# Reordering the stack DMAs of an attention kernel, with a semaphore per head

**Profiler page.** The page is one execution under the profiler, slowest core; times in us unless marked ns, Lnnn a source line. Parts: engine busy times, 40 slices in busy tenths (PEclk is TensorE's granted clock), DMA queues, the critical chain, the costliest instruction groups (busy, mean ns, idle before and its releaser), DMA issues.

```text
span 677.6 us, 21209 instructions
## 1 busy us (share of the span) xinstructions
PE 612.9 (90%) x7312; PEld 420.0 (62%) x7312; DVE 594.2 (88%) x1949; ACT 555.5 (82%) x1107; POOL 454.5 (67%) x521
## 2 busy tenths in 40 slices
PE   3368999999999999999999999999999999999784
PEld 1025676667666776677756766677666666667562
DVE  5787999999999999999989999899999989899732
ACT  3238898879988898889988899789988799789771
POOL 3005697758876687658876587658876588667882
PEclk9769999999999999999999999999999999999897
DMA  8432333343234343434334333433343234423200
GB/s 252 96 93 49 87 85 79 84 95 94 66 95 95 78 102 74 96 92 101 77 81 94 80 93 82 94 84 85 87 94 88 71 96 95 95 68 91 49 2 16
DMA packets 67595, 58.27 MB, mean 86 GB/s; under 512 B 8608, under 2 KB 67104, under 8 KB 67488
## 3 DMA queue, kind: packets, MB, share of 16 engines
q1 hardware_dynamic: 67488, 56.91, 35.0%
HBM read 4.32 MB, written 2.10 MB: 9 GB/s over the span
## 4 chain that ended last, share of the span: by engine, by line
DVE 35%; PE 34%; SPq 13%; DMA 8%; issue 8%; POOL 1%; ACT 1%; DVEq 0%; POOLq 0%
DVE approx L625 11%; PE job L722 11%; PE score L722 9%; DMA stack<-qk 8%; PE y L722 6%; PE approx L722 5%; DVE qk L595 5%; SPq L322 4%; SPq L321 4%; DVE y L652 3%; DVE mx L625 3%; DVE v_lo L589 3%; DVE yT L598 3%; DVE mx L632 2%; PE job L757 2%
## 5 line engine op out<-in xcount | busy, mean ns | idle before, releaser
L391 POOL TENSOR_TENSOR p_lo<-p,p_hi 128x512 f16<-128x512 f32 x256 | 305.5, 1195 | 157.3 <-ACT p_hi L477 157.2
L625 DVE CUSTOM_DVE_ANT_0 approx<-approx,maskb 128x512 f32<-128x512 f32 (+3 forms) x512 | 242.8, 507 | 26.9 <-PE approx L722 24.8
L470 ACT ACTIVATE p<-score 128x512 f32<-128x512 f32 x320 | 192.3, 601 | 62.7 <-PE score L722 59.1
L722 PE MATMUL score<-stack 128*128 128x512 f16 (+7 forms) x1024 | 223.7, 302 | 0.5 <-ACT p L470 0.4
L477 ACT ACTIVATE p_hi<-p 128x512 f16<-128x512 f32 x320 | 204.3, 639 | 1.7
L722 PE MATMUL y<-v_hi,p_hi 128*128 128x65 f16 x1280 | 150.6, 195 | 4.3 <-POOL p_lo L391 2.4
L722 PE MATMUL y<-v_lo,p_hi 128*128 128x64 f16 x1280 | 150.7, 194 | 0.0
L722 PE MATMUL y<-v_hi,p_lo 128*128 128x65 f16 x1280 | 150.5, 194 | 0.0
L722 PE MATMUL approx<-stack 128*128 128x512 f16 (+3 forms) x512 | 124.2, 305 | 25.1 <-DMA stack<-qk 20.0
L722 PEld LDWEIGHTS y<-v_hi,p_hi 128*128 128x128 f16 x1280 | 120.6, 98 | 22.5 <-issue 3.2
L722 PEld LDWEIGHTS y<-v_lo,p_hi 128*128 128x128 f16 x1280 | 119.2, 99 | 8.5 <-issue 0.5
(11 more groups left out here) (78 smaller groups left out, 965.9 us busy)
## 6 DMA issues: line engine op xcount, KB each, us to landing
stack<-qk SPq DMA_DIRECT2D x384, 128.0 KB, 2.5
xs<-x_dram SPq DMA_DIRECT2D x8, 256.0 KB, 5.6
out_dram<-res SPq DMA_DIRECT2D x8, 256.0 KB, 2.6
stack<-mrow SPq DMA_DIRECT2D x64, 2.0 KB
w_raw<-wqT_dram SPq DMA_DIRECT2D x1, 512.0 KB, 4.0
w_raw<-wkT_dram SPq DMA_DIRECT2D x1, 512.0 KB, 5.9
w_raw<-wvT_dram SPq DMA_DIRECT2D x1, 512.0 KB, 6.8
w_raw<-wo_dram SPq DMA_DIRECT2D x1, 512.0 KB, 8.1
```

Of the source, the lines that this page charges most:

```text
L391: pool.tensor_tensor(p_lo[:, p % 2, s], p32[:, p % 2, s], p_hi[:, p % 2, s], ALU.subtract).then_inc(p_lo_pool, 1)
L470: nc.scalar.activation(p32[:, p % 2, c * 512:(c + 1) * 512], score_bank[(CH * p + c) % 2][:, :], ACT.Exp, scale=SCALE).then_inc(exp_done, 1)
L625: last = V.tensor_tensor_reduce(src[:, at:at + w], src[:, at:at + w], maskb[:, T - w:T], 1.0, LOWEST, ALU.add, ALU.max, mx[:, b, h * TT + ...
L722: return nc.tensor.matmul(o, l, r, start=start, stop=stop)
```

**Old kernel.**

- time, median of 3 runs: 677.85 us (677.84 to 679.88)
- profiled execution: time, span of its records: 679.47 us, 677.6 us
- busy: TensorE matmul, VectorE, ScalarE, GpSimd: 612.9, 594.2, 555.5, 454.5 us
- VectorE busy from 100 to 600 us, per 100 us: 93.10, 94.54, 94.47, 93.77, 92.57 us
- ScalarE rounds Q or K (L463), mean: 610 ns
- VectorE makes the low part (L595), mean: 683 ns
- one stack DMA, from issue to landing, median: 2.5 us
- granted TensorE clock from 50 to 600 us: 1.00 of full speed

**Task.**

```python
xn = _layernorm(x)                        # x: (8, 512, 128)
q, k, v = (einsum('ntc,hdc->nhtd', xn, w) for w in (w_q, w_k, w_v))   # 16 heads of 64
a = einsum('nhtd,nhsd->nhts', q, k) / sqrt(64)
a = softmax(where(causal, -inf, a), axis=3)
y = einsum('nhts,nhsd->nthd', a, v).reshape(n, t, -1)
ffn = (relu((xn @ Win + bin_)[..., None] * W1 + b1) * W2).sum(-1) + b2
return x + y @ w_o + ffn @ Wout + bout
```

**Patch.** The six DMAs of a pair come in another order and have other semaphores. First, for each head, the two that fill the rows read by the approximate scores (K's and Q's high parts; K's high and Q's low part beneath); they wait until ScalarE has rounded K (`hi_done`) and VectorE has made Q's low part (`job_read`, one job less). Then, once VectorE has made K's low part, the two that copy Q's high and K's low part for the exact scores. Each head's first two have a semaphore (`st_in`), the last two share one (`mx_in`). Chunk 0 of `approx` waits for head 0, chunk 1 for head 1, and the exact scores for the last two; ScalarE waits for all three before it overwrites Q and K.

```diff
-            def stack_up(g, p, done):
+            def stack_up(g, p, high, done):
                 b, s = p % 2, p % SB
-                sp.wait_ge(job_read, done)
+                sp.wait_ge(hi_done, high)
+                sp.sem_inc(sp_on, 1)
+                sp.wait_ge(job_read, done - 1)
                 sp.sem_inc(sp_on, 1)
                 if positive(g - SB + 1):
                     sp.wait_ge(score_done, CH * (g - SB + 1))
                     sp.sem_inc(sp_on, 1)
                 for h in range(2):
                     r = slice(h * D, (h + 1) * D)
-                    sp.dma_start(stack[0:D, s, K_ST:Q_ST + 1, h, :], qk[r, b, KH:QH + 1, :]).then_inc(stacked[s], 16)
-                    sp.dma_start(stack[0:D, s, Q_MX:K_MX + 1, h, :], qk[r, b, QH:KL + 1, :]).then_inc(stacked[s], 16)
-                    sp.dma_start(stack[D:P, s, K_ST:Q_ST + 1, h, :], qk[r, b, KH:QL + 1:3, :]).then_inc(stacked[s], 16)
+                    sp.dma_start(stack[0:D, s, K_ST:Q_ST + 1, h, :], qk[r, b, KH:QH + 1, :]).then_inc(st_in[s][h], 16)
+                    sp.dma_start(stack[D:P, s, K_ST:Q_ST + 1, h, :], qk[r, b, KH:QL + 1:3, :]).then_inc(st_in[s][h], 16)
+                sp.wait_ge(job_read, done)
+                sp.sem_inc(sp_on, 1)
+                for h in range(2):
+                    r = slice(h * D, (h + 1) * D)
+                    sp.dma_start(stack[0:D, s, Q_MX:K_MX + 1, h, :], qk[r, b, QH:KL + 1, :]).then_inc(mx_in[s], 16)
...
-                        act.wait_ge(stacked[(which - 2) % SB], 96 * uses(n, which - 2))
+                        for h in range(2):
+                            act.wait_ge(st_in[(which - 2) % SB][h], 32 * uses(n, which - 2))
+                        act.wait_ge(mx_in[(which - 2) % SB], 32 * uses(n, which - 2))
...
             def approx(n, p, c):
-                if c == 0:
-                    pe.wait_ge(stacked[p % SB], 96 * uses(n, p))
+                if c < 2:
+                    pe.wait_ge(st_in[p % SB][c], 32 * uses(n, p))
...
             def scores(n, p, c):
                 if c == 0:
+                    pe.wait_ge(mx_in[p % SB], 32 * uses(n, p))
                     pe.wait_ge(mrow_in[p % SB], 16 * uses(n, p))
```

More of the change, by code:

```diff
@@ L241, in transformer_block @@
         job_read = sem("job_read")
-        stacked = [sem(f"stacked{s}") for s in range(SB)]
+        st_in = [[sem(f"st_in{s}_{h}") for h in range(2)] for s in range(SB)]
+        mx_in = [sem(f"mx_in{s}") for s in range(SB)]
         mrow_in = [sem(f"mrow_in{s}") for s in range(SB)]
@@ L335, in prologue @@
             def prologue():
-                for kind, which, k, _, _ in numbered_prologue():
+                for kind, which, k, h, _ in numbered_prologue():
                     if kind == "K":
@@ L339, in prologue @@
                             maxima(which - 2, which - 2)
-                        stack_up(which, which, k + 1)
+                        stack_up(which, which, h + 1, k + 1)
             def body(n, first, last):
@@ L348, in body @@
                     for c in range(CH):
-                        for kind, which, k, _, _ in table[slot, c]:
+                        for kind, which, k, h, _ in table[slot, c]:
                             if kind == "K":
-                                stack_up(PAIRS * n + which, which, k + 1)
+                                stack_up(PAIRS * n + which, which, h + 1, k + 1)
                             if kind == "R":
```

**Predicted.** VectorE was to set the pace once the approximate scores' DMA waits went. 19 us from 64 steady slots and nearly 3 us from the prologue, taken as 20, gave 677.85 - 20 = 658 us, range 645 to 671.

**Effect.** Faster: a run takes 1.7% less time than it did.

The changed kernel took 666.71 us (median of 4 runs, 665.80 to 667.12), the kernel before 677.85 us (now over 4 runs, 676.91 to 679.88): a ratio of 0.983, 95% interval 0.9805 to 0.9855. It is faster by 11.1 us; 658 us had been forecast. The profiled executions, 679.47 and 667.12 us with spans of 677.6 and 665.3 us, differ by 12.3 us.

The account below looks back on a forecast made before the run.

Parts of the forecast that it names:

- the wait falls away: Approximate scores, steady state: all their waits for stack DMAs go, including TensorE's weight load's 25.1 us between 100 and 600 us.
- The lead of the first chunk: Approximate scores, first chunk: what it needs is issued near 308.6 instead of 312.38, some 3.8 us earlier.
- the term for the steady slots: Steady loop: slots fall from about 9.4 us on average to about 9.1, giving 19 us over 64 slots.
- a slot of 9.99 us whose chain ran through the DMA queue: Steady loop: this slot was set against one of 8.67 us whose chain ran through VectorE.
- VectorE was taken to set the pace in all slots: Steady loop: VectorE, about 94% busy, sets the pace once the approximate scores' waits are gone.
- VectorE's 17.6 us of waiting for approximate scores: Between 100 and 600 us: VectorE waited 17.6 us for the matmuls behind TensorE's weight load, which waited for stack DMAs.
- The prologue: First pair of heads, before the steady slots: gains nearly 3 us.
- the way to a slower time: Exact scores wait an extra 0.15 us for K's low part in 64 slots: about 687 us; chance of slower 0.04.

Follow-up runs that it names:

- the lighter output projection: Changed kernel with two of three products of the output projection (the low parts) left out: 642.71 us, ratio 0.9459.

**Why the forecast of a gain was right and its size wrong.**

**The main cause.** A slot is the work for one pair of heads, and eight slots, counted from 0, make a batch. Before, the approximate scores waited for all six stack DMAs of a pair, and the sixth landed with nothing to spare: in a clean slot of 8.67 us the weight load had waited 0.32 us for it without delaying the matmuls. Where a DMA was issued late or landed late, by up to 1.7 us, TensorE stood idle, and that slot or the one behind it grew, by as much as 1.5 us. Slots 1 to 3 of a batch hold 9.6 of the 10.4 us that seven batches of the profiled execution gained. The change takes the two DMAs that K's low part holds up out of that wait, and this alone is the gain: with the first four DMAs started as late as before and a single wait for those four the kernel took 666.27 us, with the full change 666.71, before 677.85 to 679.55; seven batches took 525.37, 525.09 and 535.50 us. The early start and the semaphore per head bring nothing beside it that the times show.

**Right: the wait falls away.** The forecast took all steady waits of the approximate scores for stack DMAs away. TensorE's weight load had waited 25.1 us for them between 100 and 600 us; after, no such row is left. The lead of the first chunk, how much earlier the last DMA that it needs is issued, was put at 3.8 us and is 3.5 us. The Trainium skill, page "DMA: Bandwidth & Descriptors", section "Rules for kernel authors", says to issue a DMA early and wait on its semaphore late, so that its fixed cost overlaps; the trace agrees, with landings of 2.4 to 4.2 us that cost the steady slots nothing once the lead was there.

**Wrong: the term for the steady slots.** It said that slots would fall from 9.4 us on average to 9.1, which gives 19 us over 64; no row gave the 9.1, and 19 and the nearly 3 of the prologue make 22, of which 20 were taken. Over seven batches the slots fell from 535.50 / 56 = 9.56 us to 525.09 / 56 = 9.38, by 0.19 us or 10.4 us in all. Two steps failed. First, a slot of 9.99 us whose chain ran through the DMA queue was set against one of 8.67 us whose chain ran through VectorE, as if they had the same work. They are slots 0 and 2 of a batch, and after the change they take 9.93 and 8.66 us. The DMA's landing was 37% of the chain of the slot of 9.99 us, but the wait cost that slot 0.06 us and the slot 1 behind it 0.89 us, since TensorE made up there the matmuls that it had not got through: 0.95 us for two slots, not the 1.32 us between 9.99 and 8.67 for one. Second, VectorE was taken to set the pace in all slots, though TensorE was busy longer in the page before, 612.9 us against 594.2. In slots 6, 7 and 1 TensorE sets it: with six matmuls less in slots 6 and 7 and four less in slot 1 they fell from 9.94, 9.93 and 9.13 us to 8.65, 8.64 and 8.41, the kernel took 642.71 us, and VectorE was busy 98.8% between 100 and 500 us. VectorE's 17.6 us of waiting for approximate scores were put down to the DMAs; 16.8 us stayed. Nearer to the gain was a row that the forecast didn't use, the 9.4 us for which TensorE's matmuls, not its weight load, stood idle for stack DMAs between 100 and 600 us: the kernel gained 9.1 us in that stretch.

**The prologue** was given nearly 3 us. The first row of maxima came 1.64 us earlier (31.24 against 32.88 us), but the start of the first stack DMA moves by up to 1.5 us between runs with the same prologue (22.07 us, and 20.54 with the lighter output projection). Counted from that start the row came after 9.17 us in both, against 11.28 before: a gain of 2.1 us.

**Given back at the end.** In the profiled pair 13.6 us had been gained when the last row but one of the maxima was issued, and 12.3 at the end. The stretch behind the last of these rows took 35.60 us against 34.84, at a mean granted clock of 0.80 against 0.84; why wasn't tried.

**Not seen: the way to a slower time.** The forecast had named one, that the exact scores wait for K's low part, now issued last. No row of the waits after, from 100 to 600 us, shows a score waiting for a stack DMA.

**Why 0.84 us isn't enough and 1.3 is.** With the early start but a wait for all six DMAs, a lead of 0.84 us, the kernel took 670.36 us: seven batches took 527.62 us against 525.09 with the full change, since delays larger than the lead still showed, and the prologue kept its wait. If each us of lead had shortened the chain, 0.84 us would have given 675 and 1.3 us 674; they gave 670.36 and 666.27. So the lead works as a margin: it takes from each delay up to its own size, and what goes beyond the delays brings nothing.

**What to carry to other kernels.**

Group the slots of a steady loop by their place in the period before forecasting from one of them: a long slot may be long by its work. A chain that runs through a wait tells that the wait ended last, not by how much. The price is how far the slot and the one behind it lie above their own best repetitions, since an engine that idled can make up its work a slot later. Where a transfer lands just in time, a margin near the spread of its landings can bring the whole gain: here 1.3 us, in a run whose landings took 2.4 to 4.4 us, brought all that could be measured, and more brought nothing.

**What had not been expected of the hardware.**

The same DMA of 128 KB doesn't always take the same time. Of 384 issues in the kernel before, the usual one took SyncE 0.61 us, but 27 took over 0.85 and up to 1.93 us, and the landing, 2.5 us in the median, came up to 4.2 us after the issue. The late ones come in clusters: in each of the five slots that began from 497.67 to 537.74 us the slowest landing took 3.6 to 4.2 us, and in the five behind them, from 547.93 to 585.56 us, none took over 2.6 us. What delays them wasn't tried. The Trainium skill, page "DMA: Bandwidth & Descriptors", section "Anatomy of one DMA — SWDGE (gpsimd) path", fits another path, that of GpSimd, with a constant of some 2.0 us plus bytes over 436 GB/s, an estimate of 2.3 us for 128 KB; the median here, 2.5 us, lies near it. The landings here spread over 1.8 us from the least to the most.
